# A later release for layer 0's gathers, and one place for the target scores, in a four-layer graph network

### What is the reference?

```python
# layer 0: an MLP on each edge, a mean over the edges of a target
messages = relu(concat([x[src], x[dst], edge_attr]) @ W1 + b1) @ W2 + b2
agg = segment_sum(messages, dst) / clip(counts, 1)
# layers 1 to 3: attention (4, 4 and 8 heads), a softmax over the edges of a target
e = leaky_relu(a_src[src] + a_dst[dst], 0.2)
p = exp(e - segment_max(e, dst)[dst])
alpha = p / segment_sum(p, dst)[dst]
out = segment_sum(h[src] * alpha[:, :, None], dst)
```

### What does the change do?

In layer 0 the gathers of a chunk wait, beside `messages` of the chunk two back, for `summed[0]` of that chunk, the count that TensorE raises behind the sixth tile of its sums. In layers 1 to 3 the three pieces of the next chunk's target scores (5, 4 and 4 tiles) become one of 13, behind the transpose of the weights.

```diff
                 if not early:
                     pool.wait_ge(messages, past(l, c - 2))
                 pool.sem_inc(gather_paced, 1)
+                if l == 0 and not early:
+                    pool.wait_ge(summed[0], past(l, c - 2))
+                    pool.sem_inc(gather_paced, 1)
                 for t in range(K):
                     nc.gpsimd.indirect_dma_start(
...
                 mm(ps_sc[b][0:JH, :], sflat[:, :], ident[:, :], start=False, stop=True).then_inc(sc_ready, 1)
-                if ahead:
-                    target_scores(l, c + 1, 1 - b, 0, 5)
                 pe.wait_ge(seg_all, gpast(l, c))
...
                 last.then_inc(ends_out, 1)
-                if ahead:
-                    target_scores(l, c + 1, 1 - b, 5, 9)
                 pe.wait_ge(run_kept, gpast(l, c))
...
                 last.then_inc(carry_out, 1)
-                if ahead:
-                    target_scores(l, c + 1, 1 - b, 9, K)
                 if l == 1:
...
                 pe.wait_ge(wgt_ready, gpast(l, c))
                 nc.tensor.transpose(ps_wgt, wgt[0:JH, :], ident[0:JH, 0:JH]).then_inc(wgt_turned, 1)
+                if ahead:
+                    target_scores(l, c + 1, 1 - b, 0, K)
                 pe.wait_ge(memb_ready, past(l, c))
```

### Where does the old version spend its time?

How to read it: one execution, slowest core, us unless ns; L and a number is a source line. 1 busy time by engine, 2 the same in 40 slices (tenths; PEclk the granted TensorE clock), 3 DMA queues, 4 the chain that set the end, 5 groups by cost and what they waited for, 6 DMA issues and landing times.

```text
span 8680.2 us, 127880 instructions
## 1 busy us (share of the span) xinstructions
PE 5879.9 (68%) x35163; PEld 5281.1 (61%) x35164; DVE 5961.7 (69%) x14130; ACT 1254.5 (14%) x5271; POOL 6251.3 (72%) x6595
## 2 busy tenths in 40 slices
PE   5666666666667667766676766766666666766665
PEld 5666666665566656656566665655655556665654
DVE  5444444445777777777777777777777777777777
ACT  1111111111311111111121111111111111111112
POOL 5777777776677777777567777777756777777774
PEclk8888888887788888888768788788876888778786
DMA  5444444443344444444344444444434444444442
GB/s 164 129 129 130 132 130 129 129 129 102 115 120 121 124 121 120 124 120 121 93 120 121 120 124 121 120 124 120 121 102 115 123 121 121 123 121 120 124 121 75
DMA packets 497312, 1049.94 MB, mean 121 GB/s; under 512 B 197734, under 2 KB 313717, under 8 KB 497005
## 3 DMA queue, kind: packets, MB, share of 16 engines
q0 software_dynamic: 206336, 462.61, 24.0%
q1 hardware_dynamic: 290630, 585.13, 19.6%
q10 hardware_dynamic: 296, 1.65, 0.1%
HBM read 1021.46 MB, written 27.41 MB: 121 GB/s over the span
## 4 chain that ended last, share of the span: by engine, by line
POOL 49%; issue 24%; DMA 11%; DVE 8%; PE 4%; DVEq 2%; ACTq 1%; ACT 1%; SPq 1%; POOLq 0%
POOL G L594 48%; DMA G<-rows,idx 9%; PE ps L763 2%; DVE msg L1258 2%; DMA idx<-in_src 2%; DVEq L1221 1%; ACTq L949 1%; PE ps L724 1%; ACT shared L929 1%; DVE acc L1247 1%; DVE msg L1351 1%; DVE acc L1612 1%; PE ps L775 1%; DVE shared L1342 0%; POOL rstd L634 0%
## 5 line engine op out<-in xcount | busy, mean ns | idle before, releaser
L594 POOL DMA_INDIRECT G<-rows,idx x6448 | 6110.6, 948 | 2072.6 <-issue 1958.0
L724 PE MATMUL ps<-msg,memb 128*128 128x136 f32 (+2 forms) x12896 | 2404.4, 366 | 788.3 <-DVE msg L1351 776.0
L724 PEld LDWEIGHTS ps<-msg,memb 128*128 128x128 f32 x12896 | 2316.0, 269 | 824.7 <-issue 421.1
L1247 DVE TENSOR_TENSOR acc<-acc,ps 128x136 f32 (+2 forms) x3472 | 1015.4, 292 | 497.3 <-DVE acc L1247 338.0
L1165 DVE TENSOR_TENSOR memb<-rel,ps 128x768 f32<-128x768 f32 x1488 | 997.0, 725 | 0.1
L763 PE MATMUL ps<-shared 128*104 128x128 f32 x4836 | 762.2, 308 | 338.0 <-ACT shared L929 332.6
L763 PEld LDWEIGHTS ps<-shared 128*104 128x104 f32 x4836 | 639.4, 191 | 417.8 <-issue 412.1
L1258 DVE TENSOR_TENSOR msg<-G,ps 128x512 f32<-128x512 f32 x496 | 258.2, 582 | 884.0 <-DMA G<-rows,idx 881.0
L763 PE MATMUL ps<-membT,shared 128*104 128x128 f32 x4836 | 688.8, 289 | 243.4 <-ACT shared L929 220.4
L742 PE MATMUL ps<-w1e,shared 128*128 128x128 f32 x3224 | 768.3, 328 | 0.0
L763 PEld LDWEIGHTS ps<-membT,shared 128*104 128x104 f32 x4836 | 573.9, 176 | 316.9 <-ACT shared L929 204.4
(11 more groups left out here) (190 smaller groups left out, 5424.0 us busy)
## 6 DMA issues: line engine op xcount, KB each, us to landing
membT<-rel_all SPq DMA_DIRECT2D x248, 832.0 KB
shared<-rel_all SPq DMA_DIRECT2D x186, 832.0 KB
G<-rows,idx POOLq DMA_INDIRECT x6448
shared<-marks_all SPq DMA_DIRECT2D x372, 156.0 KB
xT<-rel_all SPq DMA_DIRECT2D x62, 832.0 KB
shared<-in_edge_attr SPq DMA_DIRECT2D x124, 256.0 KB, 5.9
shared<-in_edge_attr SPq DMA_DIRECT2D x124, 160.0 KB, 6.2
rows<-msg SPq DMA_DIRECT2D x36, 288.0 KB, 2.7
```

Of the source, the lines that this page charges most:

```text
L594: nc.gpsimd.indirect_dma_start(G[:, b, t, 0:rows[l].shape[1]], None, rows[l], bass.IndirectOffsetOnAxis(idx[:, b, t:t + 1], 0)).then_inc(g ...
L724: last = mm(ps_sum[k // 2][:, 0:width], memb[:, b, k * P:(k + 1) * P], msg[:, b, k, 0:width], start=k % 2 == 0, stop=k % 2 == 1 or k == K - 1)
L1247: tt(a, a, ps_sum[g][:, 0:width], ALU.add).then_inc(added[g], 1)
```

### How fast was the old version?

| | |
|---|---|
| time, median of 3 runs | 8675.96 us (8673.03 to 8677.99) |
| the profiled execution's own time | 8682.61 us |
| its span | 8680.2 us |
| granted TensorE clock, mean | 0.794 |
| PE busy | 5879.9 us (68%) |
| DVE busy | 5961.7 us (69%) |
| ACT busy | 1254.5 us (14%) |
| POOL busy | 6251.3 us (72%) |
| moved by DMA | 1049.94 MB, mean 121 GB/s |

### Did it help?

Change in run time: +0.55%.

| | before | after |
|---|---|---|
| time, median | 8677.74 us (8673.03 to 8682.29, 8 runs) | 8724.55 us (8720.91 to 8730.25, 8 runs) |
| span of the profiled execution | 8680.2 us | 8722.7 us |
| granted TensorE clock, mean | 0.794 | 0.755 |

The ratio is 1.0055, with a 95% interval of 1.0044 to 1.0066. The kernel became 47 us slower.

The account below looks back on a forecast made before the run. The prediction took the kernel to be bound by the issue of its gathers on GpSimd. It summed 8676 - 1 (layers 1-3) + 5 (layer 0's wait) = 8680 us, 8 in 10 between 8660 and 8706.

Parts of the forecast that it names:

- GpSimd's gathers bound the kernel: Whole kernel: issue of 6,448 gathers on GpSimd, 948 ns each, with issue gaps fills 8,069 of 8,680 us.
- Moving the scores brings weights and messages about 2 us earlier: Layers 1-3: without the score products and their wait ahead of the segment ends, weights and messages come about 2 us earlier per chunk.
- None of it moves the gathers, 0 to -3 us in layers 1 to 3: Layers 1-3: gathers already run back to back, so the earlier chain changes the time by only 0 to -3 us.
- 26 score products in some 3.6 us, the sums at most half a microsecond earlier: Layers 1-3: TensorE's 26 score products run beside VectorE's 2 us message product, so sums start at most about 0.5 us earlier.
- The wait of layer 0 costs +5 us: Layer 0: slack shrinks from 10 to 2 us, less when rows land late; short waits in some of 124 chunks, +5 us.
- the strongest rival of the prediction: Layer 0: wait ties gathers to a slower chain, binding most chunks at 0.3 us, 8715 us; slower by over 0.2%: 0.24.
- Extra wait and increment hide in the issue gap: Layer 0: the added wait and increment instructions on GpSimd cost nothing, hidden in the gap between gathers.
- The time named for the other side: 8715 us, if layer 0's new wait binds in most chunks at 0.3 us; slower by over 0.2% had chance 0.24.

### Why was the prediction wrong?

**The main cause of the measured outcome.** The kernel got 47 us slower, by two losses on GpSimd, 24 us in layers 1 to 3 and 17 us in layer 0 of the profiled executions. In layers 1 to 3 its gathers grew longer: they carried 48.4 us over their median of 944 ns in place of 23.3. Moving the target scores alone cost 19 us (ratio 1.0022). The gathers that were long behind a VectorE instruction with two SBUF inputs were so by about what that instruction still ran beyond the gather's first 0.126 us (the median after the change). The VectorE chain now came 2 us earlier, and more such instructions were under way when a gather started. With one operand of one of them, the rescaling multiply, moved to PSUM on top of the moved scores, 15 of the 19 us came back and the 13th gathers of the chunks lost 17 us of excess. For the 5th to 7th gathers, which carry 27.6 us of the 48.4, the same cause is read from the traces alone: no run changed the operands there. The loss in layer 0 is the new wait, which alone also cost 19 us (ratio 1.0022): it held GpSimd at 40 more chunk starts of layer 0, for 24.7 us.

**GpSimd's gathers bound the kernel.** Right. Within each layer the gathers run back to back, 8,129 of the 8,680 us of the kernel before, and both losses are losses on GpSimd.

**Moving the scores brings weights and messages about 2 us earlier.** Right: the message product's median start within a chunk of layer 2 went from 10.75 to 8.75 us.

**None of it moves the gathers, 0 to -3 us in layers 1 to 3.** This is the step that failed. It took a gather's 948 ns as fixed and looked only at waits between gathers. Layers 1 to 3 took 24 us longer, with as much idle time as before. The table of waits does not show this cost: the waits of GpSimd on the messages were 24.1 us before and 27.1 after. It stood in the mean duration of all 6,448 gathers, 948 ns before and 952 ns after, and nearly all of it fell on the 4,836 of layers 1 to 3.

**26 score products in some 3.6 us, the sums at most half a microsecond earlier.** The size was off, with no price. In the kernel before, the three pieces took 3.57 us together in one chunk, at a granted clock of 1.00. In the kernel after, in one piece (L766), they took 5.29 us, and the sums (L727) follow:

```profile
3006.99 5.29 PE L766 MATMUL ps<-shared 128*104 128x128 f32 x26
...
3012.53 3.45 PE L727 MATMUL ps<-msg,memb 128*128 128x144 f32 x26
```

The granted clock was low over that length. The columns are the window, its length, TensorE's busy time and count, the granted clock, the DMA share and GB/s, in the kernel after:

```profile
3003.00:3006.99 3.99, 1.22 (x7) 0.72 0.68 252
3006.99:3009.60 2.61, 2.61 (x13) 0.50 0.49 118
3009.60:3012.28 2.68, 2.68 (x17) 0.64 0.23 55
3012.53:3015.98 3.45, 3.45 (x27) 1.00 0.27 64
```

The score products came behind a stretch in which TensorE was busy for 1.22 of 3.99 us. They ran at 0.50 for their first 2.61 us and at 0.64 for the other 2.68 us, and the sums behind them at 1.00. In the kernel before it was the sums that ran at the lower clock: 5.59 us in the chunk read, at 0.50 for the first 2.76 us and at 0.71 for the rest. Why the clock was lower in these stretches is not shown. The sums of layer 1 began 12.5 us after ScalarE's first read of their rows (median), against 11.7 before: later, not earlier. The clock did not set the time: with the spread factor in PSUM, on top of the moved scores, the mean clock was 0.755 as well, and the time was within 0.14% of before.

**The wait of layer 0 costs +5 us.** The mechanism was right and the size was not: put in alone, the wait cost 19 us. The slack was taken from the end of the sums' first part to the gather, 2.0 us in the one chunk that was read. But a held gather followed that end by 0.79 us, in all 39 cases of the kernel after, so only 1.2 us of the 2.0 were slack. And that chunk was better off than most. In the trace of the kernel before, 45 of the 121 chunks from the fourth on had their first gather less than 0.79 us behind the twelfth product of the chunk two back, or ahead of it. What they lacked sums to 31.3 us, 6.4 of it at the fourth chunk, a start-up case that was not thought of. The changed kernel waited 24 us at these chunk starts, 5.9 of them at the fourth chunk. The wait did not bind in most chunks, as the strongest rival of the prediction had it, but in a third of them, at 0.47 us on average.

**Extra wait and increment hide in the issue gap.** Right: chunk starts that were not held kept the gap of 0.30 us.

**The time named for the other side.** 8715 us was to come from layer 0 alone. Layer 0 grew by 17 us; the measured 8724.55 us lies beyond 8715 because layers 1 to 3 lost another 24.

### What carries over to other kernels?

Where one engine works back to back, compare the mean duration of its instructions over time and by place in the loop, not only its waits: a cost of 5 ns on each of 4,836 instructions is 24 us and stands in no table of waits. Where a VectorE instruction with two SBUF inputs would be running when a GpSimd gather starts, try one of them in PSUM if it can live there; here that was worth 15 us for one small operand (8712.33 to 8697.36 us). To price a wait that is added to a bottleneck engine, take off its slack the time from the releasing instruction's end to the next start (0.79 us here), and read the slack in every chunk and not in one.

### What did the runs show of the hardware that was not expected?

A 128-row gather was delayed by the rescaling multiply on VectorE, with its two SBUF inputs, only where the multiply had a lead of over 0.04 us. Multiplies of 0.44 us that began 0.14 to 0.16 us before the gather cost it 0.17 us (median of 11 in the kernel after). One that began within 0.04 us before the gather, or later, made none of 49 gathers long, and took 0.48 us itself where it began within these 0.04 us (28 cases). Of the 108 multiplies that ended within the gather's first 0.126 us one made it long, by 0.013 us.

GpSimd's gather had a median of 944 ns in four of the six profiled executions and of 947 ns in two (with the new wait alone, and with the moved scores and a later load of the marks). Over 6,448 gathers 3 ns are 19 us. This is as much as each part of the change cost, so the gathers' excess is taken here over each trace's own median. The kernel before, too, measured 8677.74 us in one session and 8692.94 us in the other; whether the same 3 ns are behind that is not shown.

In layer 0 GpSimd stalled some 1 us beyond the usual gap about every fourth chunk, 52 gathers or a multiple of that apart, inside a chunk and with no releaser shown. These stalls summed to 17 to 30 us of layer 0 in the six executions and did not follow the edits, so the 7 us by which they fell after the change prove nothing. They did not occur in layers 1 to 3.
